# Routing of a mixture of experts: running sums as matmuls, row one-hots made tile by tile, the gather index in two steps

## The edit

- The one-hot of experts, the strictly upper triangle `before` and the all-ones matrix are held in bf16 for the matmuls; constants for that, and an `iota_e` less E that saves an addition, are made ahead of the last logits.
- The total of each expert comes from one matmul with `ones`, summed over tiles by one reduction. The running sum over tiles comes from fifteen further matmuls with `ones` that add into the PSUM bank of the `before` product, each shifted by s tiles. The running sums over the eight experts (inclusive and exclusive) are one product with two 8x8 triangles and one reduction.
- The row one-hots are sixteen tensor_scalar operations, one for each tile, each with its semaphore step, and TensorE's product for a tile waits for that tile's alone. The column of ones ("found") is gone from the product; iota_t starts at -2T instead.
- row_src comes out of two operations, and row_dst out of one more that only the scatters wait for. The tile's expert numbers are computed after that, with a semaphore of their own.

```diff
--- before.py
+++ after.py
@@ -505,8 +505,12 @@
         sigf = sig[:].rearrange("p a b -> p (a b)")
         zr = [wspace[:, 512 * k:512 * k + 512].rearrange("p (k n) -> p k n", k=KD) for k in range(2)]
         lg = wspace[:, 1024:1024 + T * E].rearrange("p (t e) -> p t e", e=E)
-        eq, onehot, cum_a, cum_b, place = [
-            sigf[:, 512 + 128 * k:640 + 128 * k].rearrange("p (t e) -> p t e", e=E) for k in range(1, 6)]
+        eq, place = [sigf[:, 640 + 512 * k:768 + 512 * k].rearrange("p (t e) -> p t e", e=E) for k in range(2)]
+        before16, ones16 = [sigf[:, 512 + 64 * k:576 + 64 * k].bitcast(BF16) for k in range(2)]
+        onehot, iota_rb = [sigf[:, 768 + 64 * k:832 + 64 * k].bitcast(BF16) for k in range(2)]
+        onehot_te = onehot.rearrange("p (t e) -> p t e", e=E)
+        upto = sigf[:, 896:1024].rearrange("p (k e f) -> p k e f", k=2, e=E)
+        summed = sigf[:, 1024:1152].rearrange("p (a f) -> p a f", f=E)
         over = sigf[:, 1280:1280 + J * E].rearrange("p (j e) -> p j e", e=E)
         top = sb("top", [P, T])
         first = sb("first", [P, T])
@@ -535,6 +539,8 @@
         zero_set = sem("zero_set")
         zero_out = sem("zero_out")
         zr_ready = sem("zr_ready")
+        totals_done, row_ready, dst_ready, expert_ready = (
+            sem("totals_done"), sem("row_ready"), sem("dst_ready"), sem("expert_ready"))
         onehot_ready, rank_done, pos_ready = sem("onehot_ready"), sem("rank_done"), sem("pos_ready")
         iota_ready, places_ready, rows_done, zx_out, xb_done = (
             sem("iota_ready"), sem("places_ready"), sem("rows_done"), sem("zx_out"), sem("xb_done"))
@@ -639,7 +645,7 @@
 
             pool.wait_ge(zero_out, 16)
             pool.iota(iota_r, [[1, P]], base=0, channel_multiplier=0, allow_small_or_imprecise_dtypes=True)
-            pool.iota(iota_t, [[1, T]], base=0, channel_multiplier=0, allow_small_or_imprecise_dtypes=True)
+            pool.iota(iota_t, [[1, T]], base=-2 * T, channel_multiplier=0, allow_small_or_imprecise_dtypes=True)
             pool.iota(iota_p, [[0, 1]], base=0, channel_multiplier=1, allow_small_or_imprecise_dtypes=True)\
                 .then_inc(iota_ready, 1)
 
@@ -740,6 +746,8 @@
                     pool.indirect_dma_start(ezx[j % NEZ], None, rows_zx,
                                             bass.IndirectOffsetOnAxis(ap=row_src[:, j:j + 1], axis=0))\
                         .then_inc(ez_in[j % NEZ], 16)
+                if j == 4:
+                    pool.wait_ge(dst_ready, 1)
                 if j >= 4:
                     pool.wait_ge(y_copied, j - 3)
                     pool.indirect_dma_start(out_rows, bass.IndirectOffsetOnAxis(ap=row_dst[:, j - 4:j - 3], axis=0),
@@ -1184,7 +1192,7 @@
                 hidden(j, par, expert_of(j))
                 rows(j + 1, 1 - par)
 
-            act.wait_ge(pos_ready, 1)
+            act.wait_ge(expert_ready, 1)
             act.wait_ge(b1_in, 16)
             rows(0, 0)
             next_tile(0, 0)
@@ -1737,6 +1745,19 @@
             norm_stats(7, EARLY, T)
             for t in range(EARLY, T):
                 route_row(t)
+            n_tiles, first_tile, iota_em = tiles[:, 0, :], tiles[:, 1:3, :], tiles[:, 3, :]
+            n_cum, n_base = first_tile[:, 0, :], first_tile[:, 1, :]
+            inner, outer = (iota_e[:].unsqueeze(k).broadcast_to((P, E, E)) for k in (1, 2))
+            dve.wait_ge(iota_ready, 1)
+            st.mark(dve.tensor_copy(before16, before[:]))
+            st.mark(dve.tensor_copy(ones16, ones[:]))
+            st.mark(dve.tensor_copy(iota_rb, iota_r))
+            st.mark(dve.tensor_scalar(iota_em, iota_e[:], -float(E), None, ALU.add))
+            st.mark(dve.tensor_tensor(upto[:, 0], inner, outer, ALU.is_le))
+            st.mark(dve.tensor_tensor(upto[:, 1], inner, outer, ALU.is_lt))
+            st.wait()
+            st.mark(dve.tensor_scalar(upto[:, 1], upto[:, 1], float(P), None, ALU.mult))
+
             for step in LATE:
                 side_step(step, 0, 0)
             dve.wait_ge(ev6, steps[0].now())
@@ -1750,55 +1771,26 @@
             st.wait()
             st.mark(dve.tensor_reduce(first[:], eq, AX.X, ALU.min))
             st.wait()
-            st.mark(dve.tensor_scalar(first[:], first[:], float(E), None, ALU.add))
-            st.wait()
-            dve.tensor_tensor(onehot, iota_e[:].unsqueeze(1).broadcast_to((P, T, E)),
+            dve.tensor_tensor(onehot_te, iota_em.unsqueeze(1).broadcast_to((P, T, E)),
                               first[:].unsqueeze(2).broadcast_to((P, T, E)), ALU.is_equal).then_inc(onehot_ready, 1)
+
+            dve.wait_ge(totals_done, 1)
+            st.mark(dve.tensor_reduce(n_tiles, PS[:, 2, 0:P].rearrange("p (t e) -> p e t", e=E), AX.X, ALU.add))
+            st.wait()
+            st.mark(dve.tensor_scalar(n_tiles, n_tiles, 1.0 / P, (P - 1.0) / P - 0.5 + 0.5 / P, ALU.mult, ALU.add))
+            st.wait()
+            st.mark(dve.tensor_scalar(n_tiles, n_tiles, MAGIC, MAGIC, ALU.add, ALU.subtract))
+            st.wait()
+            st.mark(dve.tensor_tensor(summed, upto.rearrange("p k e f -> p (k e) f"),
+                                      n_tiles.unsqueeze(1).broadcast_to((P, 2 * E, E)), ALU.mult))
+            st.wait()
+            st.mark(dve.tensor_reduce(first_tile.rearrange("p k e -> p (k e)"), summed, AX.X, ALU.add))
+            st.wait()
             dve.wait_ge(rank_done, 1)
-
-            st.mark(dve.tensor_copy(cum_a, PS[:, 3, P:2 * P].rearrange("p (t e) -> p t e", e=E)))
-            st.wait()
-            st.mark(dve.tensor_copy(place, cum_a))
-            a, b = cum_a, cum_b
-            step = 1
-            while step < T:
-                st.mark(dve.tensor_copy(b[:, 0:step, :], a[:, 0:step, :]))
-                st.mark(dve.tensor_tensor(b[:, step:T, :], a[:, step:T, :], a[:, 0:T - step, :], ALU.add))
-                st.wait()
-                a, b = b, a
-                step *= 2
-
-            st.mark(dve.tensor_tensor(place, a, place, ALU.subtract))
-
-            n_tiles, n_cum, n_tmp, n_base = (tiles[:, k, :] for k in range(4))
-            st.mark(dve.tensor_scalar(n_tiles, a[:, T - 1, :], 1.0 / P, (P - 1.0) / P - 0.5 + 0.5 / P, ALU.mult, ALU.add))
-            st.wait()
-            st.mark(dve.tensor_scalar(n_tiles, n_tiles, MAGIC, MAGIC, ALU.add, ALU.subtract))
-            st.wait()
-            st.mark(dve.tensor_copy(n_cum, n_tiles))
-            st.wait()
-            a, b = n_cum, n_tmp
-            step = 1
-            while step < E:
-                st.mark(dve.tensor_copy(b[:, 0:step], a[:, 0:step]))
-                st.mark(dve.tensor_tensor(b[:, step:E], a[:, step:E], a[:, 0:E - step], ALU.add))
-                st.wait()
-                a, b = b, a
-                step *= 2
-            st.mark(dve.tensor_tensor(n_base, a, n_tiles, ALU.subtract))
-
-            st.mark(dve.tensor_tensor(over, a.unsqueeze(1).broadcast_to((P, J, E)),
-                                      iota_j[:].unsqueeze(2).broadcast_to((P, J, E)), ALU.is_le))
-            st.wait()
-            st.mark(dve.tensor_scalar(n_base, n_base, float(P), None, ALU.mult))
-            st.mark(dve.tensor_tensor(place, place, PS[:, 3, 0:P].rearrange("p (t e) -> p t e", e=E), ALU.add))
-            st.mark(dve.tensor_reduce(ef[:], over, AX.X, ALU.add))
-            st.wait()
-            st.mark(dve.tensor_tensor(place, place, n_base.unsqueeze(1).broadcast_to((P, T, E)), ALU.add))
-            st.mark(dve.tensor_scalar(ef[:], ef[:], E - 1.0, None, ALU.min))
-            st.wait()
-            st.mark(dve.tensor_tensor(place, place, onehot, ALU.mult))
-            st.mark(dve.tensor_copy(expert[:], ef[:]))
+            st.mark(dve.tensor_tensor(place, PS[:, 3, 0:P].rearrange("p (t e) -> p t e", e=E),
+                                      n_base.unsqueeze(1).broadcast_to((P, T, E)), ALU.add))
+            st.wait()
+            st.mark(dve.tensor_tensor(place, place, onehot_te, ALU.mult))
             st.wait()
             st.mark(dve.tensor_reduce(posf[:], place, AX.X, ALU.add))
             st.wait()
@@ -1807,33 +1799,36 @@
             st.wait()
             st.mark(dve.tensor_scalar(place_tile[:], place_tile[:], MAGIC, MAGIC, ALU.add, ALU.subtract))
             st.wait()
-            dve.wait_ge(iota_ready, 1)
             st.mark(dve.scalar_tensor_tensor(out=posf[:], in0=place_tile[:], scalar=-float(P), in1=posf[:],
                                              op0=ALU.mult, op1=ALU.add))
             st.mark(dve.tensor_tensor(at_tile[:, :, 0, :], iota_j[:].unsqueeze(1).broadcast_to((P, T, J)),
                                       place_tile[:].unsqueeze(2).broadcast_to((P, T, J)), ALU.is_equal))
             st.wait()
-            st.mark(dve.tensor_tensor(at_row, iota_r.unsqueeze(1).broadcast_to((P, T, P)),
-                                      posf[:].unsqueeze(2).broadcast_to((P, T, P)), ALU.is_equal))
```

(92 more changed lines are left out.)

## The computation

```python
x = x + _L0_xattn_ref(_layernorm(x, axis=-1), ctx_1024, ctx_1024)
x = x + _L0_ffn_ref(_layernorm(x, axis=-1), L0_ffn_w_gate, L0_ffn_w_up, L0_ffn_w_down)
x = x + _L1_xattn_ref(_layernorm(x, axis=-1), ctx_1024, ctx_1024, L1_xattn_Wq, ..., 0)
x = x + _L1_ffn_ref(_layernorm(x, axis=-1), L1_ffn_W1, L1_ffn_b1, L1_ffn_W2, L1_ffn_b2, L1_ffn_Wr, L1_ffn_br)

def _L1_ffn_ref(x, W1, b1, W2, b2, Wr, br):
    B, S, D, F, E = (2, 256, 256, 512, 8)
    router_logits = jnp.einsum('bsd,de->bse', x, Wr) + br
    expert_idx = jnp.argmax(router_logits, axis=-1)
    h = jax.nn.relu(jnp.einsum('bsd,edf->ebsf', x, W1) + b1[:, None, None, :])
    y = jnp.einsum('ebsf,efd->ebsd', h, W2) + b2[:, None, None, :]
    onehot = jax.nn.one_hot(expert_idx, E, dtype=x.dtype)
    out = jnp.einsum('ebsd,bse->bsd', y, onehot)
    return out
```

## The kernel as it stood

| | |
|---|---|
| time before, median of 3 | 797.61 us (797.24 to 797.83) |
| profiled execution, its own time | 793.15 us |
| its span in the profile | 791.1 us |
| TensorE matmul busy | 637.4 us (81%) |
| VectorE busy | 530.2 us (67%) |
| ScalarE busy | 417.8 us (53%) |
| GpSimd busy | 210.4 us (27%) |
| chain that ended last, by engine | PE 56%, DVE 22%, ACT 12%, issue 8% |

### One profiled run, no edit

The page is one execution under the profiler, slowest core; times in us unless marked ns, Lnnn a source line. Parts: engine busy times, 40 slices in busy tenths (PEclk is TensorE's granted clock), DMA queues, the critical chain, the costliest instruction groups (busy, mean ns, idle before and its releaser), DMA issues.

```text
span 791.1 us, 16285 instructions
## 1 busy us (share of the span) xinstructions
PE 637.4 (81%) x5592; PEld 483.6 (61%) x5593; DVE 530.2 (67%) x1167; ACT 417.8 (53%) x662; POOL 210.4 (27%) x247
## 2 busy tenths in 40 slices
PE   3479879884999958799658988898888785199996
PEld 3367757663444437688546766666666554189995
DVE  8787777677345999645557787787787633635553
ACT  7477867664437989634127655655565441012221
POOL 1362949100002860100220220220120000136662
PEclk9699999997899989989869999999999995579998
DMA  8820000001000010000500000000006221023330
GB/s 229 239 44 2 2 2 2 2 2 54 0 0 0 0 54 0 1 0 0 211 2 2 2 1 2 0 0 0 0 30 209 71 108 62 24 69 102 102 96 22
DMA packets 28566, 34.60 MB, mean 44 GB/s; under 512 B 6034, under 2 KB 23700, under 8 KB 28388
## 3 DMA queue, kind: packets, MB, share of 16 engines
q1 hardware_dynamic: 25572, 25.79, 10.7%
q0 software_dynamic: 2944, 8.13, 3.5%
HBM read 25.72 MB, written 7.47 MB: 42 GB/s over the span
## 4 chain that ended last, share of the span: by engine, by line
PE 56%; DVE 22%; ACT 12%; issue 8%; DMA 0%; POOL 0%; DVEq 0%; ACTq 0%; POOLq 0%
PE PS L2060 6%; PE PS L2327 6%; PE PS L2128 6%; PE PS L2337 5%; PE PS L2241 4%; PE PS L2213 2%; PE PS L2225 2%; PE PS L2172 2%; PE PS L1937 2%; DVE negm L1661 2%; PE PS L2227 2%; PE PS L2187 2%; DVE neg L1313 2%; PE PS L2162 2%; PE PS L2000 2%
## 5 line engine op out<-in xcount | busy, mean ns | idle before, releaser
L1661 DVE TENSOR_REDUCE negm<-PS 128x2 f32<-128x512 f32 x128 | 86.9, 686 | 24.0 <-PE PS L2213 22.8
L2060 PE MATMUL PS<-zT,wspace 128*128 (+1 forms) x192 | 85.6, 609 | 2.8 <-DVE zT L1461 2.8
L2060 PEld LDWEIGHTS PS<-zT,wspace 128*128 128x128 f32 x192 | 37.4, 196 | 49.7 <-issue 41.4
L2225 PE MATMUL PS<-arena 96*128 96x256 bf16 x256 | 64.5, 278 | 2.7 <-ACT sig L1114 1.8
L1114 ACT ACTIVATE pt_more<-PS 128x512 f32<-128x512 f32 x64 | 38.2, 598 | 49.7 <-PE PS L2227 48.1
L2227 PE MATMUL PS<-sig,select_row 96*128 96x256 bf16 x256 | 64.1, 277 | 0.0
L889 ACT ACTIVATE sig<-PS 128x512 f32<-128x512 f32 x64 | 38.4, 600 | 34.9 <-PE PS L1989 34.8
L1313 DVE TENSOR_REDUCE neg<-PS 128x4 f32<-128x512 f32 x64 | 43.9, 686 | 16.6 <-PE PS L1957 16.1
L1465 DVE TENSOR_REDUCE amax<-arena (+1 forms) x48 | 32.7, 681 | 30.2 <-ACT arena L962 30.0
L740 POOL DMA_INDIRECT arena<-rows_zx,row_src x23 | 24.6, 1072 | 106.0 <-DVE row_src L1836 99.3
L2172 PE MATMUL PS<-identb,zT 128*96 128x128 bf16 x512 | 41.6, 228 | 13.3 <-DVE zT L1594 6.8
(11 more groups left out here) (300 smaller groups left out, 1668.3 us busy)
## 6 DMA issues: line engine op xcount, KB each, us to landing
arena<-in_L_ffn_W_dram SPq DMA_DIRECT2D x2, 4096.0 KB, 13.9
zT<-in_ctx_dram SPq DMA_DIRECT2D x4, 512.0 KB, 9.1
X<-in_x_dram SPq DMA_DIRECT2D x4, 512.0 KB, 9.5
rows_zx<-X SPq DMA_DIRECT2D x4, 512.0 KB, 4.1
rows_zx<-zT SPq DMA_DIRECT2D x4, 512.0 KB, 3.1
arena<-work SPq DMA_DIRECT2D x4, 400.0 KB
pt_more<-in_ctx_dram SPq DMA_DIRECT2D x1, 1024.0 KB, 5.2
zT<-in_ctx_dram SPq DMA_DIRECT2D x1, 1024.0 KB, 5.2
```

The costliest lines, as they stand in the source:

```text
L1661: dve.tensor_reduce(negm[:, :, h], s_bank[h % 2], AX.X, ALU.max, negate=True).then_inc(max_done, 1)
L2060: ins = pe.matmul(PS[:, f, :], wT[:, k, P * f:P * f + P], zT[:, k, ds(cc * CH, CH)], start=(k == 0), stop=(k == KD - 1))
L2225: pe.matmul(st_bank[h % 2][:, k, :], stackT[par][1][:, h, P * k:P * k + P], stackT[par][0][:, h, :], start=True, stop=False)
```

## Timing with the edit

Change in run time: -0.69%.

| | before | after |
|---|---|---|
| median of 20 runs | 794.85 us | 789.01 us |
| lowest and highest | 787.64 and 798.43 | 784.48 and 793.16 |
| span of the profiled execution | 791.1 us | 787.3 us |

The ratio of after to before is 0.9931, 95% interval 0.9907 to 0.9956: 5.5 us less on 794.85, the interval being 3.5 to 7.4 us. The median before was 797.61 us in the first three runs and 794.85 in twenty. Either kernel scatters from run to run by more than the change is worth: 10.8 us before and 8.7 after.

A forecast was written before the change was run, and what follows sets the result against it. The prediction took VectorE's serial routing sequence as the bound, with TensorE idle until the gather indices exist. Its savings summed to 6.7 us, all on the path; it forecast 791.2 us, range 788.5 to 794.3.

The forecast's parts named there:

- The row one-hots: VectorE's row one-hots, 4.19 us: sixteen at 0.11 us, scaled tile one-hots and last product make 2.9, so 1.3 us less.
- the dropped addition: Routing on VectorE: no addition to first any more, 0.2 us less.
- the whole chain lies on the path: Routing, last logits to gather index: one VectorE sequence sets the end, so all 6.7 us of savings count.
- the expert list: Routing's end: the expert list, about 1.1 us, goes behind the gather.
- The running sums with the list: Routing, 675.02 to 679.73 us: 4.71 us replaced by five short operations, about 1.4 us, so 3.3 us less.
- the bf16 one-hot's products: VectorE's wait for the one-hot's matmuls: bf16 cuts 1.31 us to about 0.45, 0.85 us less.
- the place steps: Routing on VectorE: fewer interleaved operations among the place steps, 0.2 us less.
- the index: End of the routing, up to row_src: 1.25 us becomes 0.4, 0.85 us less.
- The clock: TensorE in the expert stage, first two tiles at 0.50, later ones at 1.00: when the clock returns was left open.
- at the same moment as before: Expert stage: TensorE's clock returns no earlier although work begins earlier; about half of the gain is lost.
- as long after the restart: Expert stage: TensorE's clock returns as long after work restarts as before; all of the gain is kept.
- Three more tiles at half clock: Expert stage: clock stays at half, each tile 3.7 us longer, giving 802 us; strongest way to slower, slower given 0.03.

## Afterwards

### Why the prediction was right in its sum, and where one step was wrong

The main cause: VectorE's serial chain from the last logits to the gather's index became 6.0 us shorter, 9.48 us instead of 15.48, and but for the chain's own small products TensorE had nothing to do until that index existed and the first gather had landed. The measured gain is 5.5 us (interval 3.5 to 7.4). With the running sums put back on VectorE alone, the chain was 12.29 us, so that part holds 2.8 us. The last part alone on the kernel before (narrower products, index in two operations, experts' numbers later) gave 1.88 us. The row one-hots put back into one operation cost 0.18 us. With the bf16 products of the one-hot (0.93 us) and the dropped addition (0.21), both read from the two traces, these make the 6.0 us.

- **That the whole chain lies on the path: right.** The sum of the steps was 6.7 us and the chain lost 6.0. The forecast of 791.2 us from 797.61 was a gain of 6.4, 0.3 less than the sum, for which the prediction gives no reason; the medians are 794.85 and 789.01. The gain is the better part of the forecast. The time itself was off by 2.2 us, since the median before of three runs had been 2.8 us above that of twenty, and it lies only 0.5 us inside the range of 788.5 to 794.3. The constants added ahead fell into VectorE's wait for logits, which is still 4.05 us long (5.03 before), and the expert list, 1.15 us, ran while the gather was under way.
- **The running sums with the list (3.3 us said), the bf16 one-hot's products (0.85), the dropped addition (0.2), the place steps (0.2), the index (0.85): right.** Measured were 3.33, 0.93, 0.21, 0.18 and 0.85. These came from counting operations with a wait between them, at 0.2 us for a few columns and 0.33 for 128.
- **The row one-hots: mis-sized.** 1.3 us were forecast and 0.50 measured, and 0.32 of the 0.50 come from the found column (a column of ones) that left the products. The step that failed was the estimate of 0.11 us for each of sixteen operations, 1.8 us in all; they took 2.68. 0.11 is the 0.32 us of one operation with 368 elements times 128/368, as if nothing in it were fixed, although one with 23 elements took 0.18. They start 0.16 us apart. Eight such operations in a stretch in which VectorE otherwise waits did so too, with or without a semaphore step each, and only with a constant in place of the per-partition scalar did they come down to 0.10. Sixteen of them thus held VectorE for 2.68 us, where the single operation over 2048 elements had taken 2.29; the overlap with the products gave back little more than the difference.
- **The clock: the point was rightly left open, but neither of the two cases came, and it was looked for in one place only.** The cases were that TensorE's clock returns in the expert stage at the same moment as before, at the cost of half the gain, or as long after the restart. By the granted clock (0.82 from 700 to 705 us before, 0.91 from 695 to 700 after) an estimate puts the return at 701.8 and 695.9 us, which is 10.2 and 6.1 us after the first transposes. So it came earlier than in either case: the second expert tile's products took 3.78 and 2.08 us, and that made 1.9 us. That these 1.9 us are clock is shown, since with TensorE kept busy by unused matmuls the expert stage took 95.6 us before and 95.5 after. Whether the change brings the earlier return is open. The kernel before with the new index part alone, its routing still 13.6 us, also had 2.05 us there. But it shares with the changed kernel the shorter pause between the last products and the first transposes, 4.42 and 4.29 us against 5.51, and there is one trace without it. Against a lasting 1.9 us speak the whole times: with the routing's 6.0 us and 0.4 us between index and first transposes they would make 8.3, outside the interval of 3.5 to 7.4, unless something ahead of the routing takes a part back. Three more tiles at half clock, the prediction's way to a slower kernel, did not come: in the changed kernel the clock was at 1.00 from 697 to 702 us.
- **The larger swing lay ahead of the routing.** The code up to there is the same but for the few constants, and VectorE makes these only at 668.96 us. The routing began at 671.9 us in the kernel before, at 676.4 in the changed one, and at 668.9 and 679.4 in two variants of the changed one. The granted clock from 640 to 650 us was 0.83, 0.56, 1.00 and 0.50 in the same order. Four more traces of either kernel's variants, all with 0.83 there, began it at 671.2 to 673.3. That is 10 us of scatter, as wide as that of the whole times, and of both signs for the changed code. No price of the change is seen in it, and the clocks parted more than 15 us before the first constant was made; but five traces of the changed code, 674.0 us on average, against three of the old, 671.8, can't rule out one of a few microseconds. That the clock is the only reason for the scatter was not tested.

The Trainium skill's page "TensorE: Matmul & The Clock Gate", section "What's actually happening", says that the warm-up is run-variable: the same kernel shows other counts of slow matmuls according to the clock gate's phase at its start. The traces agree: behind waits for the gather of 4.3 to 4.5 us the first tile's sixteen products took 3.78, 3.70 or 3.55 us in different executions.

The Trainium skill's page "VectorE: DVE Perf Modes", section "The TRN2 errata — SBUF-src ops pay a fixed extra latency per instruction", puts such an operation at 58 cycles and the elements divided by the mode's factor, at 0.96 GHz. For 128 elements at four a cycle that is an estimate of 0.094 us. From one start to the next the trace agrees for the constant scalar, 0.10 us, and not for the per-partition scalar, 0.16 us, and the measurement decides. A single one of them lasts longer than the estimate, 0.19 and 0.25 us. In the Trainium skill the same page, section "The DRAIN you can't avoid", says of eight copies that a semaphore after each costs nothing extra, and the groups of eight agree: 1.38 us with and 1.39 without.

### What to carry to other kernels

Where one engine works through a chain of tiny dependent operations while all others wait, the chain's length is the number of its links times what a link takes (0.2 to 0.33 us here), so fold links into matmuls or wider reductions, and put what only later work needs behind the hand-over. Splitting one wide operation to overlap it with its consumer pays only if the pieces' fixed time stays below what is overlapped: sixteen pieces, in bf16 where the single operation had read fp32, gained 0.18 us in all. For a gain below the scatter of the runs, measure the stretch between two landmarks in the trace, and give the whole time only over many runs.

### What the runs showed of the hardware that I had not expected

- In a row of equal operations a tensor_scalar of 128 bf16 elements starts every 0.16 us with a per-partition scalar and every 0.10 us with a constant; 64 elements instead of 128 save only 0.015 us.
- The same code, but for a few constants, ran up to 10 us apart by the start of the routing (668.9 to 679.4 us), with granted clocks of 0.50 to 1.00 from 640 to 650 us.
- With TensorE kept busy through the pause the expert stage took 95.5 us, against 97.3 to 97.6 us in five executions with an idle TensorE and 99.5 in one. By that the low clock cost the stage 3.9 us in the kernel before and 2.1 in the changed one.
